# Half of the softmax's exponentials moved to ScalarE with the sums taken in the same instructions, and the feed-forward norm's mean and squares moved off VectorE

## What was changed

In three of four slots (`by_head`, T % 4 not 0) VectorE subtracts the maximum and sums the exponentials for the lower eight heads alone. For each of the upper eight heads ScalarE reads the scores in PSUM and does subtraction, exponential and sum in one instruction (bias and accum_out), 128x64 each; these eight stand in ScalarE's list behind the emptying of the ps_g banks and ahead of the mask for the next tile. The reciprocal of the sums goes from its place behind the sums to the start of the next slot. The factor 8 of the scores goes into the rotation tables. In the feed-forward norm TensorE multiplies by the centering matrix (identity less 1/128) where it transposed before, so that the mean is taken off; ScalarE sums the squares (four instructions of 128x128 with accum_out), GpSimd makes the variance and its inverse root, and VectorE's statistics go away, as does GpSimd's product of mean and rstd.

```diff
--- before.py
+++ after.py
@@ -747,6 +747,16 @@
             return it
 
 
+def by_head(T):
+
+    return T % NT != 0
+
+
+def exp_count(T):
+
+    return sum(9 if by_head(k) else 1 for k in range(T))
+
+
 def out_chunks(T):
 
     it, t = divmod(T, NT)
@@ -849,13 +859,13 @@
         sm = early.place("sm", [128, 2, 2 * H])
         ln_ss, guess, step = (early.place(n, [128, 2 * H]) for n in ("ln_ss", "guess", "step"))
         rn = early.place("rn", [128, 2, 2 * H])
-        ss_max = early.place("ss_max", [128, H])
-        den = early.place("den", [128, H])
+        neg_max = early.place("neg_max", [128, 2, H])
+        den = early.place("den", [128, 2, H])
         rden = early.place("rden_l", [128, 2, H])
-        stats = early.place("stats", [128, NT, 6])
-        mv = early.place("mv", [128, NT, 2])
+        center = early.place("center", [128, D])
+        dev = early.place("square_sums", [128, NT])
+        var = early.place("variance", [128, NT])
         rstd = early.place("rstd", [128, NT])
-        nmr = early.place("nmr", [128, NT])
         stats_c, mv_c = early.place("stats_c", [128, B * NT, 6]), early.place("mv_c", [128, B * NT, 2])
         rstd_c = early.place("rstd_c", [128, B * NT])
         PT = early.place("PT", [128, H, 2, W])
...
@@ -1038,6 +1046,7 @@
                 nc.gpsimd.memset(kT[:, :, 0:W], 0.0).then_inc(s_init, 1)
                 nc.gpsimd.memset(xw[:], 0.0).then_inc(s_init, 1)
                 nc.gpsimd.memset(xs2[:], 0.0).then_inc(s_init, 1)
+                nc.gpsimd.tensor_scalar(center[:], keep.ident[:], 1.0, -1.0 / D, ALU.mult, ALU.add).then_inc(s_init, 1)
 
             def tables(layer, t):
 
@@ -1084,11 +1093,12 @@
                                         ALU.mult).then_inc(norm_done, 1)
 
             def rstd_of(it):
+                pool.wait_ge(dev_done, it + 1)
+                nc.gpsimd.tensor_scalar(var[:], dev[:], 1.0 / D, EPS, ALU.mult, ALU.add).then_inc(var_done, 1)
                 pool.wait_ge(var_done, it + 1)
-                nc.gpsimd.tensor_tensor(rstd[:], mv[:, :, 1], keep.half[:, 0:NT], ALU.pow).then_inc(rstd_done, 1)
-                pool.wait_ge(rstd_done, it + 1)
-                pool.wait_ge(neg_done, it + 1)
-                nc.gpsimd.tensor_tensor(nmr[:], mv[:, :, 0], rstd[:], ALU.mult).then_inc(nmr_done, 1)
+                if it:
+                    pool.wait_ge(f_free, fi["ln", it - 1] + 1)
+                nc.gpsimd.tensor_tensor(rstd[:], var[:], keep.half[:, 0:NT], ALU.pow).then_inc(rstd_done, 1)
 
             def last_rstd(i):
                 _, tiles = FINAL[i]
@@ -1241,14 +1251,14 @@
 
             def ffn_in(it):
                 if it == LAST:
-                    pe.wait_ge(sub_done, NTILE)
+                    pe.wait_ge(exp_done, exp_count(NTILE))
                     pe.wait_ge(last_xs2, 4)
                     ps = keep.ps_2[:, 1, :]
                 else:
                     ps = bank_f("ln", it)
                     pe.wait_ge(xs2_moved, 32 * (it + 1))
                 for t in range(NT):
-                    last = nc.tensor.transpose(ps[:, 128 * t:128 * t + 128], xs2[:, 128 * t:128 * t + 128], ident[:])
+                    last = nc.tensor.matmul(ps[:, 128 * t:128 * t + 128], xs2[:, 128 * t:128 * t + 128], center[:], start=True, stop=True)
                 last.then_inc(l_full if it == LAST else f_full, 1)
 
             def ffn_norm(it):
...
@@ -1437,6 +1447,8 @@
 
             def seed_scores(T):
                 act.wait_ge(sub_done, T)
+                if by_head(T - 1):
+                    act.wait_ge(exp_done, exp_count(T))
                 src = mask[:, 0 if T % NT == 0 else 1]
                 for e in range(2):
                     last = nc.scalar.copy(ps_s[:, e], src)
@@ -1444,20 +1456,39 @@
 
             def exps(T):
                 act.wait_ge(sub_done, T + 1)
-                nc.scalar.activation(P[:, T % 2], P[:, T % 2], ACT.Exp, scale=QK_SCALE).then_inc(exp_done, 1)
+                heads = slice(0, 8 if by_head(T) else H)
+                nc.scalar.activation(P[:, T % 2, heads, :], P[:, T % 2, heads, :], ACT.Exp).then_inc(exp_done, 1)
+
+            def upper_exps(T):
+                if T >= 2:
+                    act.wait_ge(rden_done, T - 1)
+                for h in range(8, H):
+                    nc.scalar.activation(P[:, T % 2, h, :], ps_s[:, 1, h - 8, :], ACT.Exp, bias=neg_max[:, T % 2, h:h + 1],
+                                         accum_out=den[:, T % 2, h:h + 1]).then_inc(exp_done, 1)
 
...
 
+            def square_sums(it):
+                final = it == NIT - 1
+                ps = keep.ps_2[:, 1, :] if final else ps_f
+                act.wait_ge(*((l_full, 1) if final else (f_full, fi["ln", it] + 1)))
+                if it:
+                    act.wait_ge(g_full, gi["xn", it - 1] + 1)
+                    act.wait_ge(var_done, it)
+                for t in range(NT):
+                    last = nc.scalar.activation(xn[:, t, :], ps[:, 128 * t:128 * t + 128], ACT.Square, accum_out=dev[:, t:t + 1])
+                last.then_inc(dev_done, 1)
+
             def norm(it):
                 final = it == NIT - 1
                 ps = keep.ps_2[:, 1, :] if final else ps_f
-                act.wait_ge(nmr_done, it + 1)
+                act.wait_ge(dev_done, it + 1)
+                act.wait_ge(rstd_done, it + 1)
                 for t in range(NT):
-                    last = nc.scalar.activation(xn[:, t, :], ps[:, 128 * t:128 * t + 128], ACT.Identity,
-                                                bias=nmr[:, t:t + 1], scale=rstd[:, t:t + 1])
+                    last = nc.scalar.activation(xn[:, t, :], ps[:, 128 * t:128 * t + 128], ACT.Identity, scale=rstd[:, t:t + 1])
                 last.then_inc(l_free if final else f_free, 1)
 
             def take_xnT(it):
@@ -1484,12 +1515,16 @@
                             take_xnT(gates)
                 if is_tile(T):
                     take_x(T)
+                if is_tile(T) and by_head(T):
+                    upper_exps(T)
                 if is_tile(T) and is_tile(T + 1):
                     seed_scores(T + 1)
                 if gates is not None:
                     for k in range(3):
                         gate(gates, k)
                     act.preload_act_table_set(LN_EXP)
+                if ffn_at("ln", T) is not None:
+                    square_sums(ffn_at("ln", T))
                 if next_values(T):
                     take_value_weights(*next_values(T))
                 if is_tile(T + 3):
...
@@ -1558,17 +1594,29 @@
             def maxima(T):
                 s = ps_s[:].rearrange("p e j k -> p (e j) k")
                 dve.wait_ge(s_full, T + 1)
-                nc.vector.tensor_reduce(ss_max[:], s, AX.X, ALU.max).then_inc(max_done, 1)
+                if T >= 2:
+                    dve.wait_ge(exp_done, exp_count(T - 1))
+                nc.vector.tensor_reduce(neg_max[:, T % 2], s, AX.X, ALU.max, negate=True).then_inc(max_done, 1)
                 dve.wait_ge(max_done, T + 1)
                 if T >= 2:
                     dve.wait_ge(pt_done, T - 1)
-                nc.vector.tensor_tensor(P[:, T % 2], s, each(ss_max[:]).broadcast_to([128, H, 2 * W]), ALU.subtract).then_inc(sub_done, 1)
+                n = 8 if by_head(T) else H
+                nc.vector.tensor_tensor(P[:, T % 2, 0:n], s[:, 0:n], each(neg_max[:, T % 2, 0:n]).broadcast_to([128, n, 2 * W]),
+                                        ALU.add).then_inc(sub_done, 1)
 
             def sums(T):
-                dve.wait_ge(exp_done, T + 1)
-                nc.vector.tensor_reduce(den[:], P[:, T % 2], AX.X, ALU.add).then_inc(den_done, 1)
+                n = 8 if by_head(T) else H
+                dve.wait_ge(exp_done, exp_count(T) + 1)
+                if T >= 2:
+                    dve.wait_ge(rden_done, T - 1)
+                nc.vector.tensor_reduce(den[:, T % 2, 0:n], P[:, T % 2, 0:n], AX.X, ALU.add).then_inc(den_done, 1)
+
+            def invert_sums(T):
                 dve.wait_ge(den_done, T + 1)
-                nc.vector.reciprocal(rden[:, T % 2], den[:]).then_inc(rden_done, 1)
+                dve.wait_ge(exp_done, exp_count(T + 1))
+                if T >= 2:
+                    dve.wait_ge(norm_done, T - 1)
+                nc.vector.reciprocal(rden[:, T % 2], den[:, T % 2]).then_inc(rden_done, 1)
 
             def transpose_p(T):
                 dve.wait_ge(norm_done, T + 1)
@@ -1612,21 +1660,6 @@
                 dve.wait_ge(o_full, oi["attn", it, half] + 1)
                 base = (it % B) * S + 256 * half
                 nc.vector.tensor_tensor(x[:, base:base + 256], ps_o[:, 0:256], x[:, base:base + 256], ALU.add).then_inc(o_free, 1)
-
-            def norm_stats(it):
-                if it == NIT - 1:
-                    dve.wait_ge(l_full, 1)
-                    ps = keep.ps_2[:, 1, :]
-                else:
-                    ps = full_f("ln", it)
-                for t in range(NT):
```

(21 more changed lines are left out.)

## The program it belongs to

```python
def local_attention(q, k, v):              # b, h, n, d = 4, 16, 512, 64;  w = 32
    ...
    bk2, bv2 = (look(bk), look(bv))        # the window's own 32 keys and the 32 before
    sim = jnp.einsum('bhwie,bhwje->bhwij', bq, bk2) * QK_SCALE     # QK_SCALE = 8
    sim = jnp.where(mask, -jnp.finfo(sim.dtype).max, sim)
    attn = jax.nn.softmax(sim, -1)
    out = jnp.einsum('bhwij,bhwje->bhwie', attn, bv2)
    return out.reshape(b, h, n, d)

def attn_layer(x, Wqkv, qs, ksc, Wo):
    ...
    q = l2norm(q) * qs
    k = l2norm(k) * ksc
    q = q * cos * scale + rotate_half(q) * sin * scale
    k = k * cos * inv + rotate_half(k) * sin * inv
    return local_attention(q, k, v).transpose(0, 2, 1, 3).reshape(b, n, INNER) @ Wo

def ffn_layer(x, g, bln, W1, b1, W2, b2):
    mu = x.mean(-1, keepdims=True)
    var = ((x - mu) ** 2).mean(-1, keepdims=True)
    xn = (x - mu) / jnp.sqrt(var + 1e-05) * g + bln
    a, gate = jnp.split(xn @ W1 + b1, 2, -1)
    return a * jax.nn.gelu(gate, approximate=False) @ W2 + b2

for i in range(6):
    x = attn_layer(shift_tokens(x), Wqkv[i], q_scale[i], k_scale[i], Wo[i]) + x
    x = ffn_layer(shift_tokens(x), ln_g[i], ln_b[i], W1[i], b1[i], W2[i], b2[i]) + x
```

## The kernel as it stood

| | |
|---|---|
| time, median of 3 runs | 1860.5 us (1857.14 to 1869.35) |
| the profiled execution | 1863.86 us, span 1861.3 us |
| TensorE (PE) busy | 1739.0 us, 93% |
| VectorE (DVE) busy | 1708.5 us, 92% |
| ScalarE (ACT) busy | 1321.3 us, 71% |
| GpSimd (POOL) busy | 1202.1 us, 65% |
| chain that ended last, by engine | PE 52%, DVE 34%, issue 8%, ACT 3%, POOL 1% |

### Its profile

The page is one execution under the profiler, slowest core; times in us unless marked ns, Lnnn a source line. Parts: engine busy times, 40 slices in busy tenths (PEclk is TensorE's granted clock), DMA queues, the critical chain, the costliest instruction groups (busy, mean ns, idle before and its releaser), DMA issues.

```text
span 1861.3 us, 48906 instructions
## 1 busy us (share of the span) xinstructions
PE 1739.0 (93%) x19904; PEld 1001.3 (54%) x19904; DVE 1708.5 (92%) x1780; ACT 1321.3 (71%) x2362; POOL 1202.1 (65%) x893
## 2 busy tenths in 40 slices
PE   8999997788999999999999999999999999999987
PEld 3233322455656566566565665665665656555654
DVE  6788977999999999999999999999999999999974
ACT  0465664767788778777887787777877887788753
POOL 3011115869697767877777877778776787777741
PEclk8699999899999999999999999999999999999998
DMA  5121111000101010110011010101100110001000
GB/s 165 50 63 54 55 36 37 10 7 17 44 16 41 16 26 13 47 41 16 11 28 47 19 36 16 28 22 39 41 16 9 32 47 16 9 18 28 13 13 23
DMA packets 61558, 58.86 MB, mean 32 GB/s; under 512 B 12912, under 2 KB 52016, under 8 KB 61344
## 3 DMA queue, kind: packets, MB, share of 16 engines
q1 hardware_dynamic: 61344, 55.83, 10.5%
HBM read 32.80 MB, written 4.39 MB: 20 GB/s over the span
## 4 chain that ended last, share of the span: by engine, by line
PE 52%; DVE 34%; issue 8%; ACT 3%; POOL 1%; DMA 1%; SPq 0%; DVEq 0%; POOLq 0%; ACTq 0%
PE ps_o L1237 8%; PE ps_g L1181 8%; PE ps_g L1225 7%; DVE rot L1609 6%; DVE ss L1587 6%; PE ps_s L1212 5%; DVE rcos L1595 4%; PE ps_g L1269 4%; DVE ss_max L1561 3%; PE ps_s L372 3%; PE ps_g L1190 3%; PE ps_f L1283 3%; DVE PT L1577 3%; DVE den L1569 3%; PE ps_g L367 3%
## 5 line engine op out<-in xcount | busy, mean ns | idle before, releaser
L1059 POOL TENSOR_TENSOR rsin<-qk,scaled_tab 128x1024 f32<-128x1024 f32 x192 | 457.6, 2405 | 19.4 <-PE ps_s L372 14.8
L1181 PE MATMUL ps_g<-wqk,xs 128*128 128x512 f32 x768 | 404.0, 609 | 14.5 <-ACT qk L1405 10.3
L1237 PE MATMUL ps_o<-zT,M 128*128 128x256 f32 x1504 | 343.7, 382 | 0.0
L1452 ACT COPY zT<-ps_g 128x512 f32<-128x512 f32 x384 | 196.5, 598 | 200.7 <-PE ps_g L1225 200.7
L1237 PEld LDWEIGHTS ps_o<-zT,M 128*128 128x128 f32 x1504 | 285.5, 191 | 69.8 <-issue 33.6
L1190 PEld LDWEIGHTS ps_g<-ident,rot 128*128 128x128 f32 x1536 | 190.4, 141 | 230.6 <-issue 147.4
L1083 POOL TENSOR_TENSOR Pl<-Pl,rden_l 128x1024 f32<-128x1024 f32 x96 | 184.5, 1922 | 174.3 <-DVE rcos L1602 150.9
L1405 ACT COPY qk<-ps_g 128x512 f32<-128x512 f32 x376 | 223.3, 594 | 65.8 <-PE ps_g L1181 54.2
L1190 PE MATMUL ps_g<-ident,rot 128*128 128x128 f32 x1536 | 231.6, 274 | 26.1 <-ACT xnT L1465 25.0
L1602 DVE TENSOR_TENSOR rcos<-rcos,rsin 128x2048 f32<-128x2048 f32 x96 | 221.8, 2310 | 12.3 <-POOL rsin L1059 2.2
L1595 DVE TENSOR_TENSOR rcos<-qk,scaled_tab 128x2048 f32<-128x2048 f32 x96 | 223.6, 2329 | 9.7
(11 more groups left out here) (165 smaller groups left out, 2750.8 us busy)
## 6 DMA issues: line engine op xcount, KB each, us to landing
wqk<-in_wqk SPq DMA_DIRECT2D x24, 256.0 KB, 4.3
xs<-xF SPq DMA_DIRECT2D x168, 32.0 KB, 1.9
Q<-q_parts SPq DMA_DIRECT2D x48, 96.0 KB
K<-k_parts SPq DMA_DIRECT2D x48, 96.0 KB
xw<-xw SPq DMA_DIRECT2D x96, 48.0 KB, 1.9
wvT<-in_wvT SPq DMA_DIRECT2D x6, 512.0 KB, 4.4
wo<-in_wo SPq DMA_DIRECT2D x6, 512.0 KB, 5.1
scaled_tab<-in_tab SPq DMA_DIRECT2D x24, 128.0 KB
```

The source lines that it names most:

```text
L1059: nc.gpsimd.tensor_tensor(r4[:, :, :, e, :], n4[:, :, :, 1 - e, :], sin[:, :, :, e, :].broadcast_to([128, 2, H, DH // 2]), ALU.mult).then_ ...
L1181: nc.tensor.matmul(bank_g("qk", T, j)[:], xs[:, it % 2, W + 128 * t:W + 128 * t + 128], wqk[:, S * j:S * j + S], start=True, stop=True).th ...
L1237: last = nc.tensor.matmul(ps_o[:, 0:256], M[(it // B) % 2][:, h, :], zT[:, h, 256 * half:256 * half + 256], start=h == 0, stop=h == H - 1)
L1452: nc.scalar.copy(zT[:, :, q0:q0 + W], full_g("z", T, w)[:].rearrange("p (h q) -> p h q", h=H)).then_inc(g_free, 1)
```

## Timing with the edit

The edit saved 1.1% of the run time.

The changed kernel takes 1839.1 us (median of 4 runs, 1836.6 to 1843.5) against 1858.8 us in the runs of before beside it. The ratio is 0.9886, 95% interval 0.9843 to 0.993: faster by 1.1%, some 20 us. The profiled executions differ by a little more, 1834.8 us of span against 1861.3. Of these 26.5 us, 18.6 lie between the start of the first slot's scores and that of the last's, 3.9 ahead of the first (327.8 against 331.7 us) and 4.0 behind the start of the last (51.0 against 55.0); what shortens the part ahead of the first slot no run here tells.

What follows compares the result with a forecast made beforehand. With VectorE relieved, TensorE was next and ScalarE tightest, holding slots 3 and 0 unchanged. Slots 1 and 2 would give 0.7 us a group, times 24 groups 17 us: 1843 us, between 1803 and 1886.

Steps and rivals of the forecast that it cites:

- VectorE's 5.3 us: Four-slot group: VectorE loses 3.6 us of subtraction and sum and 1.7 us of norm statistics, falling to 55 us.
- TensorE is right behind: Four-slot group: TensorE's 59.9 us rise by about 0.4, so a group takes about 60 us at best.
- slots 1 and 2 both give it back: Slots T % 4 = 1 and 2, where VectorE was late: about 1 us less small losses, 0.7 us a group.
- ScalarE takes over.: Four-slot group: heads add 2.9 us in each of three slots, squares 1.7; ScalarE rises from 49.0 to about 59.4 us.
- This pair stays as long as it is: Neighbouring slots T % 4 = 3 and 0: 32.2 us between two emptyings of z, claimed to stay unchanged.
- 4.4 us idle, 4.6 added: ScalarE's list in slots 3 and 0: some 4.4 us idle, 4.6 added ahead of mask, squares and emptying of z.
- its 1.7 us of VectorE: Feed-forward norm: VectorE loses the statistics, four times 0.27 us with the small steps behind them, about 1.7 us.
- 0.4 us a group: Feed-forward norm on TensorE: the centering product adds about 0.4 us to its 59.9 us in a group.

## Review

### Why the prediction was right, and where it was not

**The time and its side.** 1843 us were forecast, between 1803 and 1886, and the kernel took 1839.1, 1.1% less than before. That the size came out so well is luck in part. The six local layers run in 96 slots, one for each tile of 128 tokens, and four slots (T % 4 = 3, 0, 1, 2) make a group. The forecast was 0.7 us a group, all from the slots T % 4 = 1 and 2 and nothing from the neighbouring slots 3 and 0. A group lost 0.73 us (62.43 to 61.70), but 0.35 of them in slots 1 and 2 and 0.38 in slots 3 and 0: two errors of the same size that offset each other. The profiled executions differ by 8 us more ahead of the first slot and behind the start of the last, where the forecast had nothing.

**The main cause.** The gain comes from the softmax's part: VectorE is relieved of half of the subtraction and half of the sum in three of four slots. With this part alone the kernel took 1830.1 us, 1.5% less than before; a group went from 62.43 to 61.17 us, and VectorE's share of the chain that ended last from 34% to 14%. With everything changed but this halving the kernel took 1851.7 us. The gain is small because VectorE was only just the limit, and TensorE is the next one: with 0.43 us of TensorE's work left out of every slot of the changed kernel, slots 1 and 2 each became 0.4 us shorter, so they last what TensorE needs. The step of the prediction that the gain isn't VectorE's 5.3 us, because TensorE is right behind, held. That slots 1 and 2 both give it back held for slot 1 alone, and at half the size: slot 1 went from 15.33 to 15.00 us, slot 2 stayed at 15.0. Slot 2 was TensorE's already: with the same 0.43 us left out of the kernel before it became 0.49 us shorter.

**"ScalarE takes over."** This was the step that failed. It was priced at 0.42 us for a head and 1.7 us for the squares, 59.4 us of the 62.4 in a group; a head took 0.29 us, the squares 1.0, and the group 55.5 us of ScalarE. Nor did its load set the time: with 0.85 us of ScalarE's squares for q and k left out of every slot the kernel took 1840.1 us, the same, and ScalarE waited longer in the same list. What sets the pair of slots 3 and 0 in every second sequence, where the next layer's value weights aren't made between them, is the order of a few steps across three engines. ScalarE's norm stands ahead of the emptying of TensorE's PSUM banks and waits 1.1 or 1.7 us for GpSimd's variance and root; with that wait taken away the kernel took 1828.6 us, and slot 0 was 1.6 us shorter in these sequences. In the pairs with value weights, where the norm waited 0.06 us, slot 0 fell by only 0.2 us. There the chain of the changed kernel runs through ScalarE's heads, mask, squares and copies of the weights. The one step of it that a run made shorter, the squares for q and k, gave nothing (31.50 to 31.56 us for the pair); no run took the others away, so what sets these pairs is read from the trace and not shown.

**"This pair stays as long as it is."** It fell by 0.5 us without value weights (32.46 to 31.98) and by 0.3 with them (31.78 to 31.50). With the softmax's part alone it fell by 0.8 and 1.0, some 0.9 of that kernel's 1.26 us a group, so most of the softmax's gain lies in the very slots that were to give none. The prediction took ScalarE's list alone for the limit: 4.4 us idle, 4.6 added. It left out that the chain of before ran through VectorE's list there, 13.2 us of the pair's 31.8. Of its 4.6 us the norm's squares also don't stand ahead of the mask, as it had them, but behind it.

**The norm's part.** The prediction added its 1.7 us of VectorE to the relief as if it were worth as much as the rest, and took its cost on TensorE for 0.4 us a group. Alone this part made the kernel 0.35% faster (1851.7 us). On top of the softmax's part it costs some 9 us (1830.1 to 1839.1). Slot 3 gets 0.45 us more by the centering product where no value weights are made (12.74 to 13.19), and 0.96 where they are, where TensorE also waits longer for the banks that ScalarE empties behind its squares (6.6 us in eight such slots against 2.1). Slot 0 gives 0.1 and 0.3 back. That this is the centering product's price is argued and not shown: with 0.43 us less of TensorE's work in slot 3 the pair stayed as long as it was. Only ahead of the first slot and behind the last, where the last norm is in the open, does this part win: about 2 and 4 us when it is alone, 1.6 and 1 us on top of the softmax's part.

**VectorE's fall.** 5.3 us a group were forecast and 2.9 measured as busy. The work did go; but the product `rot` lasted 2.88 us in the mean instead of 2.29. It now often starts while GpSimd is still at its own products: 66 of its 96 executions overlap them by more than 0.1 us and took 3.18 us in the mean, the other 30 2.28 us; before the change 27 did. What that costs in time no run here tells.

### What to carry to other kernels

Where two engines are nearly full, relief for the one is worth at most the gap to the other, slot by slot: find first which slots already last the second engine's own time, and through which engine's list the chain runs in the others. Two reliefs for the same engine needn't add up: here the norm's part won 0.35% alone and lost some 9 us on top of the softmax's, so the second is to be timed on top of the first. A busy share (ScalarE went to 90% here) doesn't make an engine the limit: what counts is what stands in its list ahead of the step for which others wait.

### What the runs showed of the hardware

The variance, a GpSimd step on 128x4 numbers, took 1.89 us in the mean between 600 and 1560 us and 0.20 us in the shortest of its 24 executions. The 22 long ones, 1.80 to 2.12 us, end within 0.1 us of VectorE's product or sum of two SBUF tensors; the two short ones (0.20 us) ran where VectorE had none. VectorE's `rot` in turn stretched from 2.29 to 3.13 us when it started before GpSimd's product was done. VectorE's reductions weren't touched: 2.27 us each with GpSimd's product beside them. The timelines of the changed kernel, GpSimd:

```profile
993.77 4.68 POOL L1068 TENSOR_TENSOR rsin<-qk,scaled_tab 128x1024 f32<-128x1024 f32 x2
998.53 2.24 POOL L1075 TENSOR_SCALAR sm<-ss 128x32 f32<-128x32 f32 x1
```

and VectorE:

```profile
993.56 2.27 DVE L1635 TENSOR_REDUCE ss<-sq 128x32 f32<-128x2048 f32 x1
995.75 1.23 DVE L1625 STREAM_TRANSPOSE PT<-Pl 128x1024 f32<-128x1024 f32 x1
996.91 0.64 DVE L1612 TENSOR_REDUCE den<-Pl 128x8 f32<-128x512 f32 x1
997.47 3.13 DVE L1657 TENSOR_TENSOR rot<-rcos,rn 128x2048 f32<-128x2048 f32 x1
```

GpSimd's product ends at 998.45, `rot` at 1000.60, 2.15 us later; `sm` ends at 1000.77. So a cheap step of GpSimd is cheap only where VectorE has no product of two tensors running. The Trainium skill, "SBUF — State Buffer", section "Who interferes with whom", states this: a VectorE instruction with two SBUF inputs contends with a GpSimd instruction that reads SBUF, a reduction never does. This case's trace agrees, with the numbers above.

ScalarE's sum by accum_out is a second instruction (0.25 us in the mean for a head, 0.20 for a row of squares) and overlaps its neighbours: a 128x64 exponential from PSUM with bias and sum took 0.29 us from start to start, and the mask's copy behind the eighth started 0.35 us after the last accumulator read did.
